# The residual kept outside the chip by half, row and channel, and the second normalization's shift carried in the blur's first matrix

**Profile.** One profiled execution on the slowest core, in us unless ns is written; L12 is line 12 of the kernel. 1 busy time (PEld: TensorE's weight loads), 2 busy tenths in 40 slices (PEclk: granted clock), 3 DMA queues, 4 the chain that ended last, 5 costly groups with the idle time before them and its releaser, 6 DMA issues. The chain is left out here.

```text
span 6414.7 us, 256829 instructions
## 1 busy us (share of the span) xinstructions
PE 5579.4 (87%) x97860; PEld 4640.6 (72%) x97860; DVE 4304.0 (67%) x9677; ACT 3830.3 (60%) x8451; POOL 3961.2 (62%) x4452
## 2 busy tenths in 40 slices
PE   5998888888888888888888889888898888988895
PEld 4777777777777777777777777777777777777774
DVE  4666666676676666666766766766666666766663
ACT  2665656665566656666665666665666655666562
POOL 1566556666567665666665566665566656666665
PEclk9888988998899988889998899999899889899986
DMA  3455565555654555655565655565555556545553
GB/s 82 107 129 128 125 132 121 121 124 131 132 126 115 127 129 123 135 122 118 130 134 127 130 122 123 128 134 131 128 125 123 123 130 134 129 117 125 128 115 68
DMA packets 1371147, 790.17 MB, mean 123 GB/s; under 512 B 1184840, under 2 KB 1234312, under 8 KB 1365768
## 3 DMA queue, kind: packets, MB, share of 16 engines
q1 hardware_dynamic: 1369992, 773.90, 54.9%
HBM read 156.97 MB, written 154.14 MB: 48 GB/s over the span
## 5 line engine op out<-in xcount | busy, mean ns | idle before, releaser
L1185 POOL TENSOR_TENSOR probl<-prob,probh 98x588 f16<-98x588 f32 x1024 | 1349.2, 1318 | 349.4 <-DVE probh L1029 250.2
L1191 POOL TENSOR_TENSOR o<-osb,o 128x192 f16<-128x192 f32 x1024 | 601.0, 587 | 1449.9 <-ACT o L830 1418.0
L629 PE MATMUL pO<-vv,probh 98*49 98x34 f16 x24576 | 1019.9, 224 | 74.0 <-issue 59.9
L629 PEld LDWEIGHTS pO<-vv,probh 98*49 98x49 f16 x24576 | 868.7, 122 | 248.6 <-issue 223.1
L629 PE MATMUL pO<-vv,probl 98*49 98x34 f16 x12288 | 989.2, 228 | 2.0 <-issue 2.0
L822 ACT ACTIVATE mov<-pT 12x98 f16<-12x98 f32 x1024 | 247.8, 242 | 999.5 <-PE pT L596 996.4
L1014 DVE TENSOR_REDUCE mx<-pS 128x12 f32<-128x588 f32 x1024 | 778.1, 760 | 33.9 <-issue 16.1
L614 PE MATMUL pT<-qst,kst 96*98 96x49 f16 x12288 | 776.5, 210 | 25.6 <-issue 25.6
L817 ACT ACTIVATE prob<-pT 98x588 f32<-98x588 f32 x1024 | 673.1, 657 | 188.0 <-PE pT L614 180.8
L629 PEld LDWEIGHTS pO<-vv,probl 98*49 98x49 f16 x12288 | 774.9, 122 | 0.0
L1029 DVE CAST probh<-prob 98x588 f16<-98x588 f32 x1024 | 600.6, 587 | 225.6 <-ACT prob L817 208.3
(11 more groups left out here) (184 smaller groups left out, 16645.6 us busy)
## 6 DMA issues: line engine op xcount, KB each, us to landing
kst<-kh SPq DMA_DIRECT2D x1536, 98.0 KB, 2.2
qst<-qh SPq DMA_DIRECT2D x1536, 49.0 KB, 2.0
qst<-mix SPq DMA_DIRECT2D x768, 98.0 KB, 2.6
kst<-mix SPq DMA_DIRECT2D x768, 98.0 KB, 2.2
vv<-cv SPq DMA_DIRECT2D x1024, 73.5 KB
xr<-x_scratch SPq DMA_DIRECT2D x128, 588.0 KB
out<-xr SPq DMA_DIRECT2D x256, 294.0 KB
x_scratch<-xm SPq DMA_DIRECT2D x128, 392.0 KB, 3.2
```

Of the source, the lines that this page charges most:

```text
L629: mm = pe.matmul(pO[64 * win:64 * win + NT, OW * hp:OW * hp + OW], b[0:98, p % 2, PW * hp + NT * win:PW * hp + NT * win + NT], vv[:, g % 2 ...
L1185: pool.tensor_tensor(probl[0:98, p % 2, :], prob[0:98, p % 2, :], probh[0:98, p % 2, :], ALU.subtract).then_inc(S["pl_p"], 1)
L1191: pool.tensor_tensor(o16[:, p % 2, C:2 * C], osb[:, p % 2, :], o16[:, p % 2, 0:C], ALU.subtract).then_inc(S["ol_p"], 1)
```

**Timings so far.**

| what | value |
|---|---|
| median of 3 runs | 6397.56 us (6381.01 to 6429.35) |
| the profiled execution | 6416.5 us, span 6414.7 us |
| TensorE matmul busy | 5579.4 us (87%) |
| VectorE / ScalarE / GpSimd busy | 4304.0 (67%) / 3830.3 (60%) / 3961.2 us (62%) |
| mean granted TensorE clock | 0.893 |
| DMA packets, bytes | 1371147, 790.17 MB; 1184840 under 512 B |

**Reference program.**

```python
x: (32, 192, 56, 56) float32
x = x + L0(gn(x), w_qkv, w_proj, b_proj, bias_table, rel_index)
x = x + L1(gn(x), offset)

def gn(v, G=32, eps=1e-5):            # no learned scale or shift
    g = v.reshape(B, G, C // G, H, W)
    return ((g - mean(g)) / sqrt(var(g) + eps)).reshape(v.shape)

def L0(x, ...):                       # 12 heads of 16, windows of 49 tokens
    q, k, v = windows(einsum('bchw,oc->bohw', x, w_qkv))
    attn = softmax(q @ k.T * scale + bias_table[rel_index])
    return einsum('bchw,oc->bohw', attn @ v, w_proj) + b_proj

def L1(x, offset):                    # 8 offsets, 24 channels share each
    disp = displace(x, round(offset))             # zeros outside the image
    d = field + (offset - round(offset))
    kernel = exp(-sum(d * d) / (2 * 0.5 ** 2)); kernel /= sum(kernel)
    return depthwise_conv5x5(disp, kernel)        # zero padding
```

**Modification.** The memory outside the chip is laid out as `(half, row, channel, column)` rather than `(channel, token)`. The store is four DMAs a chunk, whose pieces outside the chip are one image row of one channel (56 floats, 224 bytes). The read is one DMA, in step 5, with one contiguous run of 21504 bytes for each partition; before, its pieces were 224 bytes and the store's were whole chunk rows. The normalization's shift is not added by GpSimd any more. `xr` gets two more partitions that hold 1.0; the coefficient of these is the shift of either half, so that one multiplication gives `x * scale` on 112 partitions and the shift on two; and the blur's first matrix gets two more rows, the sums of its rows by half (made once, at the start, by two matmuls with the constant `ext`). The coefficients come from four matmuls that accumulate, rather than two. `xc` and the first matrix product have 114 partitions where they had 112.

```diff
 PER: "x1_out": 128 -> 256, "xr_in": 64 -> 16
-xr = sb("xr", [SY, CC * HW], F32)
+xr = sb("xr", [SX, CC * HW], F32)            # SX = SY + 2 = 114
-amat = sb("amat", [SY, 2, 2 * POS, SY], F16)
+amat = sb("amat", [SX, 2, 2 * POS, SY], F16)
-scratch = nc.dram_tensor("x1_scratch", (C, TOK), F32, kind="Internal").ap()
+scratch = nc.dram_tensor("x1_scratch", (2, HW, CC, HW), F32, kind="Internal").ap()
 # SyncE, store_x1(i, k)
-sp.dma_start(scratch[0:CM, t], xm[:, par(i), t])
-sp.dma_start(scratch[CM:C, t], xt[64 * h:64 * h + 64, par(i), CHUNK * (k % 2):CHUNK * (k % 2) + CHUNK])
+y = slice(2 * WS * k, 2 * WS * k + 2 * WS)
+for s in (0, 1):
+    sp.dma_start(scratch[s, y, 0:CM // 2].rearrange("y c x -> c y x"),
+                 xm[s::2, par(i), t].rearrange("c (y x) -> c y x", x=HW))
+    sp.dma_start(scratch[s, y, CM // 2:CC].rearrange("y c x -> c y x"),
+                 xt[64 * h + s:64 * h + 64:2, par(i), CHUNK * (k % 2):CHUNK * (k % 2) + CHUNK]
+                 .rearrange("c (y x) -> c y x", x=HW))
 # SyncE, the read
-def read_x1(y0, y1):
-    v = scratch.rearrange("(c s) (y x) -> s y c x", s=2, x=HW)
-    for s in (0, 1):
-        sp.dma_start(xr[HW * s + y0:HW * s + y1, :].rearrange("y (c x) -> y c x", x=HW), v[s][y0:y1])
+def read_x1():
+    sp.dma_start(xr[0:SY, :], scratch.rearrange("s y c x -> (s y) (c x)"))
 # step 5
-read_x1(0, HW // 2)
+read_x1()
 # step 6
-read_x1(HW // 2, HW)
 # TensorE, the blur's first product (n = SX in stage 0, SY in stage 1)
-mm = three(pM[0:SY, k], src[:, b % 2, 0, k], src[:, b % 2, 1, k], amat[:, 0, m, :], amat[:, 1, m, :])
+mm = three(pM[0:SY, k], src[0:n, b % 2, 0, k], src[0:n, b % 2, 1, k], amat[0:n, 0, m, :], amat[0:n, 1, m, :])
 # TensorE, the coefficients
-pe.matmul(o[:, :, 0:CM // 2], const("lm"), cmain, start=True, stop=True)
-pe.matmul(o[:, :, CM // 2:CC], const("lm", CT), ctail, start=True, stop=True)
+for o, g, n in ((pM[0:SX, 0:CM // 2], cmain, CM), (pM[0:SX, CM // 2:CC], ctail, CT)):
+    pe.matmul(o, const("lma", n), g[:, 0, :], start=True, stop=False)
+    pe.matmul(o, const("lmb", n), g[:, 1, :], start=False, stop=True)
 # GpSimd, blur_step(p, 10)
-pool.tensor_tensor(v, src, spread(coef[:, 0, cols], HW), ALU.mult).then_inc(S["xcm_p"], 1)
-pool.wait_ge(S["xcm_p"], nth("xcm_p", i - 1, b + 1))
-pool.tensor_tensor(v, v, spread(coef[:, 1, cols], HW), ALU.add).then_inc(S["xcf_p"], 1)
+pool.tensor_tensor(v, src, spread(coef[:, cols], HW), ALU.mult).then_inc(S["xcf_p"], 1)
```

More of the change, by code:

```diff
@@ L56 @@
 SY = 2 * HW
+SX = SY + 2
 WSC = 256.0
@@ L74 @@
 _at = 0
-for _n, _w in (("ident", 128), ("gmm", 128), ("gtm", 128), ("gmt", 128), ("gtt", 128), ("lm", SY),
+for _n, _w in (("ident", 128), ("gmm", 128), ("gtm", 128), ("gmt", 128), ("gtt", 128), ("lma", SX), ("lmb", SX),
                ("sm", CM // 2), ("kmask", 2), ("tscale", 1), ("u0", HW), ("ys", 1), ("smask", 2),
-               ("taps", TAPS), ("iota", 2)):
+               ("taps", TAPS), ("iota", 2), ("ext", SX)):
     CF[_n] = (_at, _at + _w)
@@ L97, in constants @@
     put("gtt", (gt[:, None] == gt[None]) / (2 * CPG))
-    put("lm", p[:, None] % 2 == np.arange(SY)[None] // HW)
+    put("lma", p[:, None] % 2 == np.arange(SX)[None] // HW)
+    put("lmb", p[:, None] % 2 == np.arange(SX)[None] - SY)
+    put("ext", np.concatenate([np.eye(SY), p[:SY, None] // HW == np.arange(2)[None]], 1))
     put("sm", p[:, None] // 2 == np.arange(CM // 2)[None])
@@ L104, in constants @@
     put("ys", p[:SY, None] % HW)
-    put("smask", np.stack([p < HW, (p >= HW) & (p < SY)], 1)[:SY])
+    put("smask", np.stack([(p < HW) | (p == SY), (p >= HW) & (p != SY)], 1)[:SX])
     put("taps", np.tile(np.arange(TAPS) - TAPS // 2, (128, 1)))
@@ L128, in row @@
         return self.base + self.shift
-SET_HOT, SET_GAUSS, SET_ALL = 7, 25, 45
+SET_HOT, SET_GAUSS, SET_EXT, SET_ALL = 7, 25, 35, 50
 def build(nc, x, w_in, b_out, table, rel, offset, cf, ch, scratch, out):
@@ L181, in build @@
         biasT = sb("biasT", [128, NH * NT], F16)
-        xr = sb("xr", [SY, CC * HW], F32)
+        xr = sb("xr", [SX, CC * HW], F32)
         xcf = sb("xcf", [128, 2, BC * HW], F32)
-        xc = sb("xc", [SY, 2, 2, BC * HW], F16)
+        xc = sb("xc", [SX, 2, 2, BC * HW], F16)
         z = sb("z", [SY, 2, 2, 3 * SY], F16)
-        amat = sb("amat", [SY, 2, 2 * POS, SY], F16)
+        amat = sb("amat", [SX, 2, 2 * POS, SY], F16)
         cst = sb("cst", [128, KEEP], F32)
@@ L201, in build @@
         gnb = sb("gnb", [128, 2], F32)
-        coef = sb("coef", [SY, 2, CC], F32)
+        coef = sb("coef", [SX, CC], F32)
         cmain, ctail = (xcf[0:n, b, 0:n].rearrange("p (a c) -> p a c", a=2)
@@ L229, in build @@
             "ones_in", "o_pe", "rden_d", "on_d", "oh_a", "ol_p", "x_pe", "ox_a",
-            "pj_pe", "pj_act", "x1_p", "xcm_p", "xcf_p", "xch_a", "xcl_p",
+            "pj_pe", "pj_act", "x1_p", "xcf_p", "xch_a", "xcl_p",
             "c1_pe", "z_act", "z_dve", "c2_pe", "y_dve")}
-        PER = {"x_in0": 16, "x_in": 48, "x1_out": 128, "xr_in": 64, "y_out": 8 * 16, "stack_q": 192 * NCH,
+        PER = {"x_in0": 16, "x_in": 48, "x1_out": 256, "xr_in": 16, "y_out": 8 * 16, "stack_q": 192 * NCH,
                "stack_k": 192 * NCH, "stack_t": 192 * NCH, "gn1_bn": 12, "gn2_bn": 12, "gn1_dve": 8, "gn1_pe": 2, "gn1_pool": 2,
@@ L240, in build @@
             PER[n] = PAIRS
-        for n in ("xcm_p", "xcf_p", "xch_a", "xcl_p", "c1_pe", "z_act", "z_dve", "c2_pe", "y_dve"):
+        for n in ("xcf_p", "xch_a", "xcl_p", "c1_pe", "z_act", "z_dve", "c2_pe", "y_dve"):
             PER[n] = NB
@@ L350, in build @@
         hot = [b[:, :, :].rearrange("p a t -> p (a t)") for b in (kh, mix)]
-        dist = xr[:, 0:2 * POS * HW].rearrange("p (a y) -> p a y", y=HW)
-        gauss = xr[:, 2 * POS * HW:4 * POS * HW].rearrange("p (a y) -> p a y", y=HW)
-        tapv = xr[:, 4 * POS * HW:4 * POS * HW + 2 * POS * TAPS].rearrange("p (a t) -> p a t", t=TAPS)
+        dist = xr[0:SY, 0:2 * POS * HW].rearrange("p (a y) -> p a y", y=HW)
+        gauss = xr[0:SY, 2 * POS * HW:4 * POS * HW].rearrange("p (a y) -> p a y", y=HW)
+        tapv = xr[0:SY, 4 * POS * HW:4 * POS * HW + 2 * POS * TAPS].rearrange("p (a t) -> p a t", t=TAPS)
         def banked(ap):
@@ L434, in store_x1 @@
                 sp.wait_ge(S["x1_p"], nth("x1_p", i, 4 * k + 4))
-                sp.dma_start(scratch[0:CM, t], xm[:, par(i), t]).then_inc(S["x1_out"], 16)
-                sp.dma_start(scratch[CM:C, t], xt[64 * h:64 * h + 64, par(i), CHUNK * (k % 2):CHUNK * (k % 2) + CHUNK]
-                             ).then_inc(S["x1_out"], 16)
-            def read_x1(y0, y1):
-                v = scratch.rearrange("(c s) (y x) -> s y c x", s=2, x=HW)
-                for s in (0, 1):
-                    sp.dma_start(xr[HW * s + y0:HW * s + y1, :].rearrange("y (c x) -> y c x", x=HW),
-                                 v[s][y0:y1]).then_inc(S["xr_in"], 16)
+                y = slice(2 * WS * k, 2 * WS * k + 2 * WS)
+                for s in (0, 1):
+                    sp.dma_start(scratch[s, y, 0:CM // 2].rearrange("y c x -> c y x"),
+                                 xm[s::2, par(i), t].rearrange("c (y x) -> c y x", x=HW)).then_inc(S["x1_out"], 16)
+                    sp.dma_start(scratch[s, y, CM // 2:CC].rearrange("y c x -> c y x"),
+                                 xt[64 * h + s:64 * h + 64:2, par(i), CHUNK * (k % 2):CHUNK * (k % 2) + CHUNK]
+                                 .rearrange("c (y x) -> c y x", x=HW)).then_inc(S["x1_out"], 16)
+            def read_x1():
+                sp.dma_start(xr[0:SY, :], scratch.rearrange("s y c x -> (s y) (c x)")).then_inc(S["xr_in"], 16)
             def body(i, prev, att, nxt):
@@ L462, in body @@
                             sp.wait_ge(S["y_out"], nth("y_out", i - 1, 0))
-                        read_x1(0, HW // 2)
+                        read_x1()
                     if p in (2, 6) and nxt:
                         taken = EARLY if p == 2 else 12
-                        if p == 2 and due("x1_out", i - 1, EARLY * 16):
-                            sp.wait_ge(S["x1_out"], nth("x1_out", i - 1, EARLY * 16))
+                        if p == 2 and due("x1_out", i - 1, EARLY * 32):
+                            sp.wait_ge(S["x1_out"], nth("x1_out", i - 1, EARLY * 32))
                         if due("gn2_bn", i - 1, taken):
@@ L479, in body @@
                                          xi[CM:C, h * (TOK // 2):(h + 1) * (TOK // 2)]).then_inc(S["x_in"], 16)
-                    if p == 6 and prev:
-                        read_x1(HW // 2, HW)
                     b = blur_step(p, 15, prev)
@@ L515, in _ @@
                                        stop=(half == 1), skip_group_check=True)
+            mm.then_inc(S["setup_pe"], 1)
+            pe.wait_ge(S["setup"], SET_EXT)
+            for n, bank in enumerate((pV, pQ)):
+                mm = pe.matmul(bank[0:SX, 0:POS * HW], const("ext", SY),
+                               xr[0:SY, (2 + n) * POS * HW:(3 + n) * POS * HW], start=True, stop=True,
```

(42 more changed lines are left out.)

**Outcome.** Faster: a run takes 2.7% less time than it did.

The changed kernel takes 6234.36 us (median of 4 runs, 6222.86 to 6240.57) beside 6404.65 us (6381.01 to 6429.35) for the kernel before: ratio 0.9732, 95% interval 0.9691 to 0.9773. The predicted time was 6245 us, the range 6130 to 6390 us.

A forecast was written before the change was run, and what follows sets the result against it. The prediction took TensorE, 87% of the span busy but held up by GpSimd, as nearest to the limit. Its sum was 6398 - 118 - 74 + 41, about 6245 us, with 6130 to 6390 us as the range.

The forecast's parts named there:

- The wait for `xr`: GpSimd's 31 waits for the read-back `xr`, 194.1 us in all, nearly gone: 3.8 x 31 = about 118 us gained.
- The addition: GpSimd's 512 additions, 388.3 us, mostly off the path; half the blur's 4.6 us wait counted: 2.3 x 32 = 74 us gained.
- The two more rows of the matrix: In the blur's matrices: the added rows add no columns and cost nothing.
- Given back by the clock: Over the whole kernel: 21 us of the gain given back, since the profile's mean granted clock is 0.893.
- The start and the stores: At the start and in the stores of small pieces: an estimated 20 us of added cost.
- The way to the other side: Last chunk's store before the read takes 10 us more, `xr` comes about 4 us later: about 6525 us.

**Why the prediction was right.**

**The main cause.** The kernel is 170 us faster (6404.65 to 6234.36) for two reasons of like size. First, reading the residual back in runs of 21504 bytes rather than pieces of 224 takes 9.1 us of each DMA engine per image rather than 18.2, and holds the queue for 0.35 us rather than 9.4. It lands 11.9 us after its issue; in one image of the kernel before, GpSimd could start 26.7 us after the first read's issue. So GpSimd no longer waits 194.1 us in all for it. With the layout alone the kernel took 6321.71 us, 96 us less than before (interval 65 to 108). Second, 16 additions per image of 758 ns each left GpSimd. With the shift in the matrix alone it took 6341.53 us, 77 us less than before (interval 51 to 92), net of a longer start. Some of both, 15 and 36 us, is a shorter jump of TensorE at the loop's end. Both work in the same way: GpSimd takes its work in a fixed order, and TensorE's next pair of windows hangs on the part of it that stands behind. TensorE's wait for GpSimd's `o` was 301.7 us before, 227.0 with the layout alone, 193.4 with the shift alone and 117.0 with both.

The 6.36 us by which the loop body got shorter, times 31, split as follows. The layout gives 2.65 us (82 us) and the addition's time on GpSimd 2.38 us (74 us). A shorter jump at the loop's end, told in the last section, gives 1.08 us (33 us), and 0.25 us (8 us) are left. The start takes 15.6 us back.

**The wait for `xr`, forecast at 118 us: 96 us, of which 82 by the wait.** The prediction took the idle time of TensorE in the 18 us around one such wait, 5.3 us, took 1.5 us off as what it would have lost anyway, and multiplied by 31. The mechanism holds: in the layout alone the wait fell from 194.1 to 8.8 us. The size, 3.8 us an image, was read from one image, and the 1.5 us had no row behind it; 2.65 us were measured. Under half of GpSimd's wait (82 of 185 us) came back as time.

**The addition, forecast at 74 us: right in size.** A multiplication of the same size, put on GpSimd beside the changed kernel where nothing waits for it, cost 74 us of the 382 us that it took (746 ns x 512). So one microsecond of GpSimd in this stage is worth 0.2 us of time. The prediction had halved the 4.6 us that TensorE waited for `o` in 100 us of the blur. That row counts only direct waits, and the halving was a guess; that it came out is luck in part. The two more rows of the matrix cost nothing, as forecast: the first product's matmuls took 224 to 226 ns before and 222 to 225 ns after.

**Given back by the clock, forecast at 21 us: this step was wrong.** The prediction let a busier TensorE work at the old mean clock, so that part of the gain would go. Nothing went. The granted clock rose, 0.893 to 0.904 (means over the runs 0.895 and 0.902), and TensorE's busy time fell by 36 us with 132 more matmuls; it stood 1196 us at the lower of its two levels (1.2 rather than 2.4 GHz), where it had stood 1371 us. Its idle time alone does not explain this. With the layout alone TensorE's idle time fell from 835 to 744 us and the clock stayed (0.894, mean of four runs, for 0.895). With the four old reads all in step 5 the idle time was 840 us, and the clock was 0.885. The clock rose in the two kernels in which GpSimd had lost the additions (0.900 with the shift alone, 0.902 with both), and with the added multiplication it was back at 0.894. What in TensorE's work sets it was not taken apart.

**The start and the stores, forecast at 20 us: 15.6 us.** All of it is the start. The two matmuls that make the new rows stand behind the bias table's small ones on TensorE, and VectorE waits for them. Waits of the changed kernel, then one of the kernel before:

```profile
DVE amat L970 <- PE pQ L521: 26.0, 1, 26.0
POOL grs L1219 <- DVE gneg L1099: 99.1, 1, 99.1
```

```profile
POOL grs L1206 <- DVE gneg L1085: 83.4, 1, 83.4
```

The matmuls themselves take under 4 us in all; VectorE stands for 26.0 us, and GpSimd's first instruction comes after 99.1 us of waiting rather than 83.4. The stores do cost DMA time, 12.8 us of each engine per image for 7.4, and the queue 14.8 us for 7.6. But three of an image's four chunks go out while the attention runs, and the one wait that the trace puts down to the stores is the queue's, 3.2 us an image for 2.5.

**The way to the other side.** The prediction's strongest one was that the last chunk's store in small pieces would take 10 us more. A store of `xm` lands in 3.4 us (median) where it took 3.2, and the queue waits for the last chunk 3.2 us an image rather than 2.5 (101.1 and 81.4 us in all). The pieces did not make the stores slow in the way that they had made the read slow. The Trainium skill, "DMA: Bandwidth & Descriptors", section "Specifications", gives 512 bytes as the least transfer for the full rate, with a read-modify-write below it. The trace agrees that pieces of 224 bytes are under the full rate: the same 2.4 MB took 18.2 us against 9.1 us of each engine (read) and 12.8 us against 7.4 us (stored).

**The sum.** The forecast gain was 151 us and 170 us were measured (184 us between the two profiled executions, which are the ones split above). That they lie near each other is luck in part: the wait was priced 36 us too high, and against this stand 21 us that the clock did not take and 33 us of the shorter jump, which were not forecast.

**What stays open.** The two parts alone give 5.99 us an image and the whole 6.36 us. The read is one DMA where there were four, and how much of its gain is the number and how much the size of the pieces was not tried apart. Why the clock rose and why the jump is shorter are not known.

**What to carry to other kernels.**

Where data must be broken in small pieces on one of two ways, break it where the time is free: here the stores, spread over the image, took the 224-byte pieces, and the read, on which a stage waits, got the long runs. Don't only issue a late transfer earlier: with the read's pieces unchanged and all issued in one step its own wait vanished and the kernel went to 6474.07 from 6418.14 us. The issues held the queue, another transfer behind them came late (0.7 us of waiting became 83.1), and the clock fell. An engine that is busy for 62% of the span can still hold the busiest one, since it works in a fixed order; what its work is worth can be measured by adding a dummy of the same size (74 us of time for 382 us of GpSimd here).

**What was not expected of the hardware.**

TensorE's compare-and-branch at the end of the loop body takes microseconds, and not the same in each kernel. The instructions of the loop's line for the kernel before, then for the changed one (min/median/max ns):

```profile
L368 PEldq COMPARE_BRANCH  x30: 88/2852/5299, 482.4 to 6128.2; - x30
L368 POOLq COMPARE_BRANCH  x30: 44/49/65, 482.2 to 6127.9; - x30
```

```profile
L371 PEldq COMPARE_BRANCH  x30: 88/1276/3960, 492.8 to 5954.0; - x30
```

The shortest, 88 ns, is the last of the 30, where the loop ends. The 29 that jump back took 1.09 to 5.30 us before and 0.46 to 3.96 us after. The mean of the 30 is 2.81 us before and 1.73 us after. TensorE stands still meanwhile: from its last matmul before the jump to the first behind it 2.44 us passed before and 1.30 us after, and longer jumps go with longer loop bodies (correlation 0.73 and 0.50). So about 32 us of the whole difference lie there. The other engines jump in 0.05 to 0.07 us. The Trainium skill, "Advanced Engine Details and Errata", section "Control Flow Timing", has about 108 ns for a compare-and-branch. Here the last of the 30 (88 ns) and the other engines' (49 to 68 ns in the median) lie under it, and TensorE's jumps back lie far over it (medians above); the measured times decide.

The DMA records show what this jump ends with. A queue that the page calls `instruction` moves packets of 16384 bytes, 26 an image; its line for the kernel after:

```profile
q8 instruction: 831, 13.62, 0.9%
```

In both kernels each of the 29 jumps back ended 1.36 to 1.75 us after such a packet had ended. That packet ended 1.40 us after the jump's start before and 0.32 us after, on average, and this is the whole difference of the jumps. So TensorE's jump back waits for instructions that are brought from outside, as far as the times show it; no run tried it. Why the packet comes later in one kernel is open. With the layout alone the mean jump was 2.31 us and with the old reads in one step 3.19 us; with the shift alone it was 1.60 and with GpSimd kept busy 1.69 us. So it is short in the three kernels that carry the shift in the matrix, and it does not follow GpSimd's load (1.69 and 1.73 us with and without the dummy).
